# A deformable-convolution block: the first norm's input loaded in four separate slots, and that norm one slot sooner

## The chip, the cores and the metric

The kernel runs on one core of a Trainium2 chip. The core has five engines that run side by side, each with its own instruction stream: TensorE (PE: matmuls and transposes), VectorE (DVE), ScalarE (ACT), GpSimd (POOL, here used to issue indirect gathers) and SyncE (SP, here used to issue plain DMA transfers). They wait for each other through semaphores. The metric is the device time of one execution, in microseconds (us).

## The reference, cut to what matters

The input x has 16 images of 512 channels on 32 x 32 pixels. Two residual blocks follow each other, each with a group norm (32 groups, no affine part) in front:

```
x = x + conv3x3_grouped(gn(x))        # 8 groups of 64 channels, then a
                                      # transpose(group, channel, pixel -> group, pixel, channel)
                                      # read again as 512 channels of 32 x 32
h   = relu(bn1(conv1x1(gn(x))))       # 512 -> 128 channels
off = conv3x3(h)                      # 18 channels: 9 taps, (dy, dx)
d   = deform_conv3x3(h, off)          # bilinear samples of h at tap + offset, then 128 -> 128
x = x + relu(bn3(conv1x1(bn2(d))))    # 128 -> 512
```

All in f32. The bilinear samples are addressed by data, so that they are gathered from memory.

## The kernel before, in words

The kernel is a software pipeline over images, written out by hand. A step t has 18 slots. In step t the first norm and the beginning of the grouped conv are done for image `new` = t + 2; the rest of the grouped conv, its shuffle, the second norm and the 1x1 conv into h for image `nxt` = t + 1; offset conv, sampling table and gathers for image t; and the last gathers, the out conv and the stores for image t - 1. There are 19 steps, t = -2 to 16. Small dictionaries (`SUMS`, `APPLY`, `MEAN2`, `OUT_CONV`, `STORE`, ...) say in which slot each piece stands. Each engine walks through the same steps and slots and executes what is its own, in that order; nothing but this order and the semaphores sets the time of a piece. `run` gives steps -2 to 1 and 14 to 16 as straight code and steps 2 to 13 as a loop of two rounds of six.

Names that the change and the prediction touch, with the lines of the kernel before:

- **x for the first norm.** `xc` holds one image as four quads of 128 channels, 512 KB each. SP issues all four loads at the start of a step (L302). The load of a quad waits until the previous image in `xc` is through with it (`norm1_done`). There is one `xc`, no second buffer.
- **First norm.** ACT sums x and its square for quad 0, 1, 2, 3 in slots 0, 2, 4, 5 (`sum1`, L429). PE averages over the groups in slot 6 (`mean1`, L864), DVE makes the variance in slot 8, ACT its root in slot 8, DVE the scale in slot 9. In slots 9, 11, 13, 15 ACT applies the norm and writes the f16 high part (L435, L442), and one slot after each DVE writes the f16 low part (`low1`, L641, in pairs).
- **Grouped conv and shuffle.** `group_conv` on PE (L820), copied by ACT (`conv_to_sbuf`, L414), transposed by PE (`shuffle`, L836), added to x by DVE (L651, into `xl`).
- **Second norm.** PE averages over groups in slots 11 and 13 (`mean2`, L876), at the head of the slot. DVE copies the product (L675) and makes the variance, ACT takes the root (L450).
- **Table.** For image t DVE forms differences of h at the end of slot 17 (L701 to L709). PE transposes them with h into nine tiles in slots 0 to 3 (L910), ACT copies each to one of three buffers (L481), SP stores it to the table in memory (L312, 256 KB).
- **Gathers.** 18 chunks an image, four gathers each (L364 on POOL), in a ring of three chunk buffers. POOL starts an image's gathers when all nine of its table tiles are stored. DVE interpolates chunk c in slot c + 7 (L601, L609 gives `val`), so that chunk 11 and later fall in the next step; PE transposes `val` a slot later (L788), ACT copies the transpose (`valT`, L392), PE multiplies it one slot on (L797).
- **Out conv.** For image t - 1 in slots 9 to 16: PE (`out_conv`, L805, into PSUM bank 7), ACT's relu into one of two buffers (L403), DVE adds the residual (L616), SP stores quads in slots 11, 13, 15, 17 (L322) and loads x again in shuffled order into the freed buffer (L295).
- **Start.** ACT prepares the batch-norm constants in slot 10 of step -2 (L387) and waits at the end of that step until DVE has folded them.

## Time and profile before

| | |
|---|---|
| median of 3 runs | 2052.86 us (2027.26 to 2071.38) |
| profiled execution | 2031.64 us, span 2029.8 us |
| mean granted clock of TensorE in it | 0.92 |
| PE busy | 82% of the span |
| DVE, POOL, ACT busy | 70%, 60%, 47% |
| memory traffic | 446.68 MB, mean 220 GB/s |

In the timeline a row stands for one or more equal instructions that follow each other; at its end stands in brackets how long the engine had been idle before it, and what ended that.

### The profile page before, as it was taken

What the parts mean: (1) busy time and instruction counts of PE and PEld (TensorE: products, weight loads), DVE (VectorE), ACT (ScalarE), POOL (GpSimd) and SP (SyncE); (2) the same over time, 40 slices, a digit from 0 to 9 for tenths busy, and PEclk for the clock granted to TensorE, in tenths of its full rate; (3) what the DMA queues carried; (4) which work ended last, traced back from release to release, by engine and by line L of the source; (5) the groups of instructions that cost most, each with busy time, mean ns of one, the idle gap of its engine ahead of it and who ended that gap; (6) DMA issues with size and microseconds to landing.
All of it is one profiled execution on the core that took longest, in us unless ns stands there. A gap on an engine that the chain in (4) does not pass through costs nothing.

```text
span 2029.8 us, 30610 instructions
## 1 busy us (share of the span) xinstructions
PE 1655.9 (82%) x9504; PEld 789.7 (39%) x9504; DVE 1423.5 (70%) x3577; ACT 951.5 (47%) x1411; POOL 1212.9 (60%) x1160
## 2 busy tenths in 40 slices
PE   4878888888988888888887888888888988877545
PEld 2434444344444434444443444434344443433211
DVE  5557677686877777686776768677776767766553
ACT  6645354454545545454643555455454545423221
POOL 0046666666666666666665666566666676666762
PEclk9989899999999999998999999999999898998875
DMA  7266778696787968777786877869687786767773
GB/s 216 63 196 198 217 209 272 185 284 198 220 273 206 293 187 273 199 225 256 203 267 185 254 221 221 265 201 285 194 262 211 212 271 188 230 199 223 217 213 108
DMA packets 161423, 446.68 MB, mean 220 GB/s; under 512 B 26598, under 2 KB 27238, under 8 KB 161254
## 3 DMA queue, kind: packets, MB, share of 16 engines
q0 software_dynamic: 92160, 302.06, 51.2%
q1 hardware_dynamic: 69094, 142.58, 22.3%
q8 instruction: 80, 1.31, 0.3%
q14 instruction: 89, 0.73, 0.1%
HBM read 373.23 MB, written 71.30 MB: 219 GB/s over the span
## 4 chain that ended last, share of the span: by engine, by line
PE 38%; issue 20%; DVE 13%; another core or an unknown queue 10%; ACT 8%; POOL 5%; DMA 4%; SPq 1%; ACTq 0%; DVEq 0%; POOLq 0%
PE bank L820 14%; PE bank L797 6%; POOL sb_rows L364 5%; PE bank L788 4%; DVE sb_rows L601 4%; PE bank L805 3%; PE bank L889 3%; DVE sb_val L609 3%; PE bank L910 2%; DMA sb_xc<-x 2%; DVE sb_split L641 2%; ACT sb_split L442 2%; ACT sb_norm L429 2%; PE bank L836 2%
## 5 line engine op out<-in xcount | busy, mean ns | idle before, releaser
L364 POOL DMA_INDIRECT sb_rows<-table,sb_ridx x1152 | 1208.6, 1049 | 762.5 <-issue 424.9
L820 PE MATMUL bank<-sb_split,sb_wg 128*64 128x512 f16 x4608 | 621.5, 399 | 106.2 <-issue 93.8
L601 DVE SCALAR_TENSOR_TENSOR sb_rows<-sb_rows,sb_frac 128x256 f32<-128x256 f32 x1152 | 499.9, 480 | 192.4 <-DMA sb_rows<-table,sb_ridx 169.3
L820 PEld LDWEIGHTS bank<-sb_split,sb_wg 128*64 128x64 f16 x4608 | 263.7, 112 | 432.0 <-issue 265.1
L609 DVE SCALAR_TENSOR_TENSOR sb_val<-sb_rows,sb_frac 128x128 f32<-128x128 f32 x1152 | 328.8, 347 | 28.3 <-PE bank L788 11.2
L797 PE MATMUL bank<-sb_valT,sb_wd 128*128 128x512 f32 x576 | 341.2, 676 | 2.2 <-issue 2.1
L788 PE MATMUL bank<-sb_eye_sb,sb_val 128*128 128x128 f32 x1152 | 201.8, 300 | 138.2 <-ACT sb_valT L392 75.5
L392 ACT ACTIVATE sb_valT<-bank 128x512 f32<-128x512 f32 x288 | 173.6, 603 | 230.2 <-remote 149.0
L414 ACT ACTIVATE sb_conv_sb<-bank,sb_bias 128x512 f32<-128x512 f32 x128 | 146.9, 1147 | 219.6 <-remote 119.3
L788 PEld LDWEIGHTS bank<-sb_eye_sb,sb_val 128*128 128x128 f32 x1152 | 132.7, 150 | 299.4 <-issue 258.7
L403 ACT ACTIVATE sb_res<-bank,sb_bn_t,sb_bn_s 128x512 f32<-128x512 f32 x128 | 99.5, 777 | 303.7 <-remote 168.7
L651 DVE TENSOR_TENSOR sb_xl<-bank,sb_xl 128x512 f32<-128x512 f32 x128 | 88.3, 690 | 180.9 <-remote 93.2
L805 PE MATMUL bank<-sb_mid,sb_w 128*64 128x512 f32 x512 | 156.6, 683 | 30.7 <-ACT sb_res L403 17.6
L429 ACT ACTIVATE sb_norm<-sb_xc 128x1024 f32<-128x1024 f32 x128 | 134.9, 1054 | 83.0 <-DMA sb_xc<-x 74.8
L641 DVE TENSOR_TENSOR sb_split<-sb_norm,sb_split 64x1024 f16<-64x1024 f32 x128 | 157.0, 1227 | 17.1 <-ACT sb_split L442 11.3
L442 ACT ACTIVATE sb_split<-sb_xc,sb_gs 64x1024 f16<-64x1024 f32 x128 | 158.0, 1235 | 1.7
L616 DVE TENSOR_TENSOR sb_xl<-sb_res,sb_xl 128x512 f32<-128x512 f32 x128 | 88.1, 688 | 98.6 <-ACT sb_res L403 56.2
L481 ACT ACTIVATE sb_table_sb<-bank 128x512 f32<-128x512 f32 x144 | 85.6, 596 | 150.3 <-remote 61.9
L889 PE MATMUL bank<-sb_xl,sb_w_norm 64*128 64x512 f32 x512 | 126.6, 616 | 1.8 <-ACT sb_w_norm L459 1.7
L797 PEld LDWEIGHTS bank<-sb_valT,sb_wd 128*128 128x128 f32 x576 | 94.7, 206 | 65.8 <-issue 62.3
L836 PE MATMUL bank<-sb_eye_sb,sb_conv_sb 128*128 128x128 f32 x512 | 83.8, 290 | 40.6 <-ACT sb_conv_sb L414 36.6
L852 PE MATMUL bank<-sb_h_split,sb_wo 128*64 128x512 f16 x576 | 93.6, 416 | 1.8 <-issue 1.6
(76 smaller groups left out, 1065.8 us busy)
## 6 DMA issues: line engine op xcount, KB each, us to landing
table<-sb_table_sb SPq DMA_DIRECT2D x144, 256.0 KB
sb_xc<-x SPq DMA_DIRECT2D x64, 512.0 KB
sb_xl<-x SPq DMA_DIRECT2D x128, 256.0 KB
out<-sb_xl SPq DMA_DIRECT2D x128, 256.0 KB
sb_rows<-table,sb_ridx POOLq DMA_INDIRECT x1152
sb_rows<-w_group SPq DMA_DIRECT2D x8, 288.0 KB, 9.2
sb_wd<-w_def SPq DMA_DIRECT2D x1, 576.0 KB
sb_w<-w_in SPq DMA_DIRECT2D x1, 512.0 KB
```

The lines of the kernel that those rows point to most:

```text
L364: pool.indirect_dma_start(out=rows[:, (c % RING) * PER + i, :], out_offset=None, in_=tables[u % 2], in_offset=bass.IndirectOffsetOnAxis(ap ...
L392: nc.scalar.activation(valT[:, c % 2, :], valT_ps[:, :], ACT.Copy).then_inc(val_out, 1)
L429: nc.scalar.activation(norm1[:, :], xc[:, q, :], (ACT.Identity, ACT.Square)[n], accum_out=sums1[:, n, q:q + 1]).then_inc(sums_done, 1)
L442: nc.scalar.activation(plane(split1[p, 2 * q + e, :], 1, 1, HEIGHT), xc[p, q, :].rearrange("p (r c) -> p r c", c=WIDTH), ACT.Identity, bia ...
L601: op = nc.vector.scalar_tensor_tensor(r[:, 0:2 * CH], r[:, 2 * CH:4 * CH], frac[:, parity, half * PER + i, k, 0:1], r[:, 0:2 * CH], ALU.mu ...
L609: op = nc.vector.scalar_tensor_tensor(val[:, c % 2, i * CH:(i + 1) * CH], r[:, CH:2 * CH], frac[:, parity, half * PER + i, k, 1:2], r[:, 0 ...
L641: nc.vector.tensor_tensor(plane(split1[o, 2 * q + e, :], 1, 1, HEIGHT), norm1[p, :].rearrange("p (r c) -> p r c", c=WIDTH), plane(split1[p ...
L788: op = nc.tensor.transpose(valT_ps[:, i * CH:(i + 1) * CH], val[:, c % 2, i * CH:(i + 1) * CH], eye_sb[:, :])
L797: nc.tensor.matmul(def_ps[:, :], wd[:, k * CH:(k + 1) * CH], valT[:, c % 2, :], start=k == 0, stop=k == TAPS - 1).then_inc(def_done, 1)
L805: op = nc.tensor.matmul(out_ps[64 * half:64 * half + 64, :], w2[:, g * GIN:(g + 1) * GIN], mid[:, half, :], start=True, stop=True)
L820: op = nc.tensor.matmul(pair_ps[half][64 * e:64 * e + 64, :], wg[:, 2 * q + e, k, part * GIN:(part + 1) * GIN], plane(split1[:, 2 * q + e, ...
L889: op = nc.tensor.matmul(pair_ps[half][:, :], w1_norm[p, g * CH:(g + 1) * CH], xl[p, (u + 1) % XBUFS, g, :], start=g == 0, stop=g == GROUPS ...
```

## The change

Five edits, all in the order of work or in a buffer; what is computed stays the same.

1. The four x loads of an image leave the start of the step. Quad 0 goes to slot 14 and quad 1 to slot 17 of the step before; quads 2 and 3 go to slots 1 and 2 of the step itself. For the first two images all four stay where they were. SP's steps are written out instead of looped.
2. Variance, root and scale of the first norm come one slot sooner (8, 8, 9 to 7, 7, 8), as do the applies (9, 11, 13, 15 to 8, 10, 12, 14), and with them `low1` on DVE.
3. `mean2` stands behind the slot's `group_conv` and transposes instead of ahead of them.
4. The out conv of the last image alternates between bank 7 and bank 0, and group g waits for the relu of g - 2 instead of g - 1.
5. The batch-norm constants are prepared in slot 12 instead of 10, and ACT's wait for DVE's part moves from the end of step -2 to slot 16 of step -1.

```diff
-        BATCH_NORMS = 10
+        BATCH_NORMS = 12
...
+        LOAD_X, LOAD_X_LATE = {14: 0, 17: 1}, {1: 2, 2: 3}
...
-        MEAN1, VAR1, ROOT1, SCALE1 = 6, 8, 8, 9
-        APPLY = {9: 0, 11: 1, 13: 2, 15: 3}
+        MEAN1, VAR1, ROOT1, SCALE1 = 6, 7, 7, 8
+        APPLY = {8: 0, 10: 1, 12: 2, 14: 3}
...
+        def out_bank(g, last):
+            return pair_ps[0] if last and g % 2 else out_ps
...
-                if a1:
+                def load_x(image, q):
+
+                    sp.wait_ge(norm1_done, count(3 * QUADS, image, 3 * (q + 1 - QUADS)))
+                    sp.dma_start(xc[:, q, :], x[bass.ds(image, 1), q].rearrange("a p n -> (a p) n"))\
+                      .then_inc(xc_loaded[q], 16)
+
+                if a1 and not a2:
                     for q in range(QUADS):
...
+                        load_x(new, q)
...
+                    if a1 and new + 1 < IMAGES and s in LOAD_X:
+                        load_x(new + 1, LOAD_X[s])
+                    if a1 and a2 and s in LOAD_X_LATE:
+                        load_x(new, LOAD_X_LATE[s])
...
-            run(sp, step)
+            for t in range(-2, IMAGES + 1):
+                step(t, t % CYCLE, t >= 1, 0 <= t < IMAGES, -1 <= t < IMAGES - 1, t < IMAGES - 2)
...
-            def relu_out(image, g):
+            def relu_out(image, g, last):
...
-                    if a1 and not a2 and s == SLOTS - 1:
+                    if a2 and not b and s == H_SLOT:
                         act.wait_ge(bn_chain, 4)
...
-            def out_conv(image, g):
+            def out_conv(image, g, last):
...
-                pe.wait_ge(relu_done, count(GROUPS, image, g))
+                if last and g == 1:
+                    pe.wait_ge(h_done, count(2, image, 2))
+                pe.wait_ge(relu_done, count(GROUPS, image, g - last))
...
-                    if a2 and s in MEAN2:
-                        mean2(MEAN2.index(s))
                     if s < SLOTS - 1:
                         offsets_and_table(s, 0)
...
                         transpose_values(image, c)
+                    if a2 and s in MEAN2:
+                        mean2(MEAN2.index(s))
```

How the order on three engines changes. First SP's queue over one step (t = 1, which is straight code in both; the steps after it have the same order), from the head of the step. `sb_xc<-x` are the loads for the first norm, `table` the tile stores, `sb_xl<-x` the shuffled loads. Before:

```order
L302 DMA sb_xc<-x 128x1024 x4
L312 DMA table<-sb_table_sb 128x512 x9
L295 DMA sb_xl<-x 64x2x512 x2
L322 DMA out<-sb_xl 64x2x512 x2
L295 DMA sb_xl<-x 64x2x512 x2
L322 DMA out<-sb_xl 64x2x512 x2
```

After the change, from the end of the step before:

```order
L305 DMA sb_xc<-x 128x1024
L299 DMA sb_xl<-x 64x2x512 x2
L333 DMA out<-sb_xl 64x2x512 x2
L299 DMA sb_xl<-x 64x2x512 x2
L305 DMA sb_xc<-x 128x1024
L333 DMA out<-sb_xl 64x2x512 x2
L319 DMA table<-sb_table_sb 128x512 x4
L305 DMA sb_xc<-x 128x1024
L319 DMA table<-sb_table_sb 128x512 x3
L305 DMA sb_xc<-x 128x1024
L319 DMA table<-sb_table_sb 128x512 x2
```

Two loads now stand among the stores and shuffled loads of the step before, and two between the fourth and fifth and between the seventh and eighth tile store.

Second, DVE at the end of step t = 1 (slots 15 to 17): L616 is the residual, L695 the bias of h, L651 the add of the shuffled conv, L601 and L609 the interpolation of a chunk, L641 `low1` and L701 the first difference for the table. Before:

```order
L616 TENSOR_TENSOR sb_xl<-sb_res,sb_xl 128x512
L695 TENSOR_SCALAR sb_h_bias<-bank,sb_bn_s,sb_bn_t 128x1
L651 TENSOR_TENSOR sb_xl<-bank,sb_xl 128x2x256
L601 SCALAR_TENSOR_TENSOR sb_rows<-sb_rows,sb_frac 128x256 x4
L609 SCALAR_TENSOR_TENSOR sb_val<-sb_rows,sb_frac 128x128 x4
L616 TENSOR_TENSOR sb_xl<-sb_res,sb_xl 128x512
L641 TENSOR_TENSOR sb_split<-sb_norm,sb_split 64x32x32 x2
L651 TENSOR_TENSOR sb_xl<-bank,sb_xl 128x2x256
L601 SCALAR_TENSOR_TENSOR sb_rows<-sb_rows,sb_frac 128x256 x4
L609 SCALAR_TENSOR_TENSOR sb_val<-sb_rows,sb_frac 128x128 x4
L616 TENSOR_TENSOR sb_xl<-sb_res,sb_xl 128x512
L701 TENSOR_TENSOR sb_diff<-sb_h_sb 128x1186
```

After (the same instructions with L628, L707, L663, L613, L621, L653 and L713):

```order
L628 TENSOR_TENSOR sb_xl<-sb_res,sb_xl 128x512
L653 TENSOR_TENSOR sb_split<-sb_norm,sb_split 64x32x32 x2
L707 TENSOR_SCALAR sb_h_bias<-bank,sb_bn_s,sb_bn_t 128x1
L663 TENSOR_TENSOR sb_xl<-bank,sb_xl 128x2x256
L613 SCALAR_TENSOR_TENSOR sb_rows<-sb_rows,sb_frac 128x256 x4
L621 SCALAR_TENSOR_TENSOR sb_val<-sb_rows,sb_frac 128x128 x4
L628 TENSOR_TENSOR sb_xl<-sb_res,sb_xl 128x512
L663 TENSOR_TENSOR sb_xl<-bank,sb_xl 128x2x256
L613 SCALAR_TENSOR_TENSOR sb_rows<-sb_rows,sb_frac 128x256 x4
L621 SCALAR_TENSOR_TENSOR sb_val<-sb_rows,sb_frac 128x128 x4
L628 TENSOR_TENSOR sb_xl<-sb_res,sb_xl 128x512
L713 TENSOR_TENSOR sb_diff<-sb_h_sb 128x1186
```

The last pair of `low1` has moved ahead of one chunk's interpolation, from slot 16 to slot 15.

Third, PE at the very end (the out convs of the last image). Before, all 16 matmuls go to one bank:

```order
L788 MATMUL bank4<-sb_eye_sb,sb_val 128x128 x4
L797 MATMUL bank6<-sb_valT,sb_wd 128x512 x2
L805 MATMUL bank7<-sb_mid,sb_w2 64x512 x16
```

After, they alternate (four pairs of these rows, of which two stand here):

```order
L800 MATMUL bank4<-sb_eye_sb,sb_val 128x128 x4
L809 MATMUL bank6<-sb_valT,sb_wd 128x512 x2
L819 MATMUL bank7<-sb_mid,sb_w2 64x512 x2
L819 MATMUL bank0<-sb_mid,sb_w2 64x512 x2
L819 MATMUL bank7<-sb_mid,sb_w2 64x512 x2
L819 MATMUL bank0<-sb_mid,sb_w2 64x512 x2
```

The order is the same; only the bank of every second group has changed.

## Rows read from the trace of the kernel before

**Rows 1.** The page: span; busy time of each engine, its share, instructions.

```profile
span 2029.8 us, 30610 instructions
...
PE 1655.9 (82%) x9504; PEld 789.7 (39%) x9504; DVE 1423.5 (70%) x3577; ACT 951.5 (47%) x1411; POOL 1212.9 (60%) x1160
```

**Rows 2.** The page: the chain that ended last, shares of the span by engine.

```profile
PE 38%; issue 20%; DVE 13%; another core or an unknown queue 10%; ACT 8%; POOL 5%; DMA 4%; SPq 1%; ACTq 0%; DVEq 0%; POOLq 0%
```

**Rows 3.** Who waited for the x loads of L302: us in total, times.

```profile
  ACT sb_norm L429: 81.2, 13
```

**Rows 4.** Chain of waits, in time order, x loads of steps 10 and 13: start, us.

```profile
1269.35 8.15 DMA sb_xc<-x
...
1626.68 5.49 DMA sb_xc<-x
```

**Rows 5.** Timeline, head of step 6: start, us, engine, line; in brackets idle before, releaser.

```profile
793.09 0.64 PE L852 MATMUL bank<-sb_h_split,sb_wo 128*64 128x512 f16 x4
...
794.07 1.14 DVE L609 SCALAR_TENSOR_TENSOR sb_val<-sb_rows,sb_frac 128x128 f32<-128x128 f32 x4
...
797.09 1.06 ACT L429 ACTIVATE sb_norm<-sb_xc 128x1024 f32<-128x1024 f32 x1 [8.17 <-DMA sb_xc<-x]
...
798.87 1.08 PE L788 MATMUL bank<-sb_eye_sb,sb_val 128*128 128x128 f32 x4 [5.15 <-ACT sb_valT L392]
```

**Rows 6.** Timeline, PE at the heads of steps 2, 10 and 13.

```profile
327.93 0.63 PE L788 MATMUL bank<-sb_eye_sb,sb_val 128*128 128x128 f32 x4 [1.08 <-ACT sb_valT L392]
...
1279.46 1.08 PE L788 MATMUL bank<-sb_eye_sb,sb_val 128*128 128x128 f32 x4 [5.62 <-ACT sb_valT L392]
...
1634.13 0.63 PE L788 MATMUL bank<-sb_eye_sb,sb_val 128*128 128x128 f32 x4 [2.74 <-ACT sb_valT L392]
```

**Rows 7.** Timeline of DVE at the end of step 5, ahead of rows 5.

```profile
776.66 0.69 DVE L651 TENSOR_TENSOR sb_xl<-bank,sb_xl 128x512 f32<-128x512 f32 x1 [2.80 <-remote]
...
780.74 2.48 DVE L641 TENSOR_TENSOR sb_split<-sb_norm,sb_split 64x1024 f16<-64x1024 f32 x2
...
787.23 1.38 DVE L701 TENSOR_TENSOR sb_diff<-sb_h_sb 128x1186 f32<-128x1186 f32 x1
```

**Rows 8.** Windows, last low1 to differences, two steps: us, DVE busy, PEclk, DMA, GB/s.

```profile
783.22:787.22 4.00, 3.94 (x10) 1.00 0.89 241
1261.70:1267.33 5.63, 4.03 (x11) 1.00 0.95 250
```

**Rows 9.** Windows, 12 step heads: busy PE PEld DVE ACT POOL, PEclk, DMA, GB/s.

```profile
326.00:333.00 7.00, 5.92 (x39) 3.06 (x37) 5.03 (x15) 4.93 (x10) 5.48 (x6) 1.00 1.03 387
...
797.00:804.00 7.00, 5.13 (x16) 2.48 (x17) 5.75 (x19) 4.73 (x9) 2.48 (x4) 0.52 0.96 359
...
1633.00:1640.00 7.00, 5.87 (x38) 3.21 (x39) 3.49 (x10) 4.57 (x10) 5.48 (x6) 1.00 1.01 402
sum 84.00, PE 64.91 PEld 32.33 DVE 53.16 ACT 53.35 POOL 58.38; mean PE 5.41 PEld 2.69 DVE 4.43 ACT 4.45 POOL 4.86
```

**Rows 10.** Timeline, the last out convs: PE.

```profile
2019.01 1.98 PE L805 MATMUL bank<-sb_mid,sb_w 128*64 128x512 f32 x4 [0.88 <-ACT sb_res L403]
```

**Rows 11.** Timeline, start of step -1: PE.

```profile
45.93 5.80 PE L820 MATMUL bank<-sb_split,sb_wg 128*64 128x512 f16 x36 [3.89 <-ACT sb_conv_sb L414]
```

**Rows 12.** Timeline, second norm in step 5: DVE's copy of mean2, ACT's root.

```profile
757.86 0.16 DVE L675 COPY sb_gs<-bank 128x4 f32<-128x4 f32 x1 [0.82 <-remote]
...
761.73 0.28 ACT L450 ACTIVATE sb_gs<-sb_gs,sb_eps_sb 128x2 f32<-128x2 f32 x1
```

**Rows 13.** Timeline, step 6: seventh table copy, ninth store, quad 3's sum, first gather.

```profile
814.02 0.60 ACT L481 ACTIVATE sb_table_sb<-bank 128x512 f32<-128x512 f32 x1 [1.49 <-remote]
...
818.63 0.32 SPq L312 DMA_DIRECT2D table<-sb_table_sb  x1
...
823.66 1.06 ACT L429 ACTIVATE sb_norm<-sb_xc 128x1024 f32<-128x1024 f32 x1
...
825.25 0.94 POOL L364 DMA_INDIRECT sb_rows<-table,sb_ridx  x1 [0.30 <-issue]
```

More of the change, by code:

```diff
@@ L296, in load_shuffled @@
                                      src.rearrange("a (e c) n -> (a c) e n", e=2)).then_inc(xl_loaded[q], 16)
-                if a1:
+                def load_x(image, q):
[3 more added lines that the diff above has]
+                if a1 and not a2:
                     for q in range(QUADS):
-                        sp.wait_ge(norm1_done, count(3 * QUADS, new, 3 * (q + 1 - QUADS)))
-                        sp.dma_start(xc[:, q, :], x[bass.ds(new, 1), q].rearrange("a p n -> (a p) n"))\
-                          .then_inc(xc_loaded[q], 16)
+                        load_x(new, q)
                 if a1 and not a2:
@@ L398, in deform_out @@
                                      scale=bn_s[:, 1:2]).then_inc(d_out, 1)
-            def relu_out(image, g):
+            def relu_out(image, g, last):
                 act.wait_ge(out_done, count(GROUPS, image, g + 1))
                 act.wait_ge(sum_done, count(GROUPS, image, g - 1))
-                nc.scalar.activation(res[:, g % 2, :], out_ps[:, :], ACT.Relu, bias=bn_t[:, 2 + g:3 + g],
+                nc.scalar.activation(res[:, g % 2, :], out_bank(g, last)[:, :], ACT.Relu, bias=bn_t[:, 2 + g:3 + g],
                                      scale=bn_s[:, 2 + g:3 + g]).then_inc(relu_done, 1)
@@ L490, in step @@
                     if tail and s - 1 in OUT_CONV:
-                        relu_out(t - 1, OUT_CONV[s - 1])
+                        relu_out(t - 1, OUT_CONV[s - 1], not b)
                     if s == 0 and a2:
@@ L798, in deform @@
                                  stop=k == TAPS - 1).then_inc(def_done, 1)
-            def out_conv(image, g):
+            def out_conv(image, g, last):
                 if g == 0:
                     pe.wait_ge(d_out, count(2, image, 2))
-                pe.wait_ge(relu_done, count(GROUPS, image, g))
+                if last and g == 1:
+                    pe.wait_ge(h_done, count(2, image, 2))
+                pe.wait_ge(relu_done, count(GROUPS, image, g - last))
                 for half in (0, 1):
-                    op = nc.tensor.matmul(out_ps[64 * half:64 * half + 64, :], w2[:, g * GIN:(g + 1) * GIN],
+                    op = nc.tensor.matmul(out_bank(g, last)[64 * half:64 * half + 64, :], w2[:, g * GIN:(g + 1) * GIN],
                                           mid[:, half, :], start=True, stop=True)
@@ L964, in step @@
                     if tail and s in OUT_CONV:
-                        out_conv(t - 1, OUT_CONV[s])
+                        out_conv(t - 1, OUT_CONV[s], not b)
                     offsets_and_table(s, 3)
```

## The prediction

> **What bounds the kernel now.** I read the busy times first, then the shares of the chain, then who waits for x, then one step on the timeline. PE is busy for 1655.9 of 2029.8 us (82%), DVE for 70%, no other engine for more than 60% [rows 1]. In the chain of waits PE holds 38%, 20% is issue and the rest is spread over all engines [rows 2]: no single engine sets the time, the steps lose some microseconds at several places. A step lasts 119 us (three steps lie between two x loads of the chain, (1626.68 − 1269.35) / 3 [rows 4]), a slot 6.6. A place is worth money only if PE stands there, and if what PE waits for then moves too.
>
> One such place recurs: the head of a step. SP issues the four x loads there, ACT's sum1 wants quad 0 at once and in step 6 waits 8.17 us for it [rows 5]. ACT takes its work in order, so the copy of the transposed chunk (L392) stands behind that sum, and PE's next transposes (L788) start at 798.87 in place of 793.73 (793.09 + 0.64), where PE's work before them ended [rows 5]. Over the kernel ACT waits 81.2 us for x, 13 times, one of them at the start [rows 3]; the other 12 are the heads of steps 2 to 13. PE's waits there I took one by one: 1.08 in the first (step 2), 5.62 in the longest (step 10), 2.74 in the last [rows 6], 43 us together.
>
> **The change, part by part.**
>
> *x quad 0 at slot 14 and quad 1 at slot 17 of the step before.* They are on their way four and three slots, some 26 and 20 us, before their sums; a load of x took 5.49 to 8.15 us with all four in the ring [rows 4]. On SP neither waits: low1 has let go of their quads at slots 9 and 11. So ACT's wait goes. It is worth neither 81 us nor 43, since DVE is late next. The val that L788 transposes in step 6 was done at 794.07 + 1.14 = 795.21 [rows 5], when PE was free already. L788 could start there: 798.87 − 795.21 = **3.66 us**. The same subtraction gives 1.05 in step 2, 4.10 in step 10, 1.22 in step 13, and **27 us** over the 12. Quads 0 and 1 now travel among the gathers of the end of the step. I cost that at nothing, since DVE works there on chunks that were gathered some slots earlier. If that cover is gone, 1 MB at the 359 GB/s seen after the wait [rows 9] is 2.9 us a step, 35 in all, less the time it no longer takes at the head.
>
> *The first norm one slot sooner.* On DVE the last pair of low1 (L641, 2.48 us) moves from slot 16 to 15, out of the stretch that ends in the differences (L701 at 787.23 [rows 7]) and in the val of above. In that stretch DVE has no idle time worth the name in nine of 14 steps, as in step 6 (3.94 of 4.00 us busy), and at most 1.60, in step 10 (4.03 of 5.63) [rows 8]. So val is done 2.48 us sooner less that idle time: 14 × 2.48 = 34.7, less 6.5 of idle time, less some 2 where PE's own table transposes end last: another **26 us**, 53 with the first term. The two need each other, since with the x wait in place ACT would hide DVE's gain. In slot 15 the 2.48 us are covered: DVE stood idle for 2.80 us there before L651 [rows 7]. If that cover is gone, the term is nothing. ACT's applies move to the even slots, beside the second norm's own; ACT is busy for 47% of the span [rows 1]. The variance and its root now follow PE's mean by one slot in place of two. I take 0 for both, and bound them by 1 us a step, 14.
>
> *mean2 behind group_conv and transposes.* The product reaches PE later by up to 18 matmuls of L820 (36 took 5.80 us [rows 11], so 2.9) and one group of transposes (1.08 [rows 5]): 4.0 at worst, in a stretch of slow clock. DVE took its result at 757.86 and ACT came to its root at 761.73 [rows 12], 3.9 later. The cover is as long as the delay: 0, with 1 us a step as the bound if ACT comes sooner than that.
>
> *The last out convs in two banks.* L805 takes 1.98 us, then waits 0.88 for the relu of its bank [rows 10], before each of the last seven. With two banks it runs through: 7 × 0.87 = **6 us**, up to 10 if the clock, at its lower level there, rises.
>
> *Startup.* PE stood for 3.89 us before the conv at 45.93, because ACT's first conv copy stood behind a wait for the batch-norm constants [rows 11]; that wait moves one step on. I take **5 us** (3.89, and 1 for the copies that queued behind it), bounds 3 and 6. The SP loop written out: 0, its work per step is the same.
>
> *Clock.* In the 7 us about the end of the wait PE's granted clock is 0.52 in step 6, after PE had stood for 5.15 us; in steps 2 and 13, with 1.08 and 2.74, it is 1.00 [rows 9]. The mean of the 12 is 0.73 and PE is busy for 64.91 us in them [rows 9]: the full clock would give 64.91 × 0.27 = 17 us at most. Some heads with long waits keep most of the clock, and not all of PE's time is on the path: **5 us**, bounds 0 and 17.
>
> *Quads 2 and 3 among the table stores.* Quad 3 goes out behind the seventh table store, whose copy ends at 814.62; its sum comes at 823.66 [rows 13], 9 us for a load that took 5.49 to 8.15. Quad 2, behind the fourth, has longer. But stores five to nine now stand behind x on SP's ring. The ninth is issued at 818.63 and the first gather from the new table starts at 825.25 [rows 13], 6.6 us later. No row shows how a table store fares behind an x quad. Bounds: 0 (it lands beside it) and 8.15 a step (all of the longest load). I take the lower end with 0.5 us a step, **6 us lost** over 12, since half of the x traffic that fills the DMA engines after the wait (a share of 0.96 in step 6 [rows 9]) has left.
>
> The Trainium skill (DMA: Bandwidth & Descriptors, section Queues, rings and completion order) has the descriptors of one queue row consumed in ring order on each DMA engine. This speaks against the placing: the ninth store would pay for what is left of quad 3 ahead of it. By it the term would go toward the upper end, which is the third rival.
>
> **The sum:** −27 − 26 − 6 − 5 − 5 + 6 = −63 against the profiled run of 2031.6 us: 1969. The median of the runs shown, 2052.9, is 21 above the profiled run, the lowest, 2027.3, is 4 below it; I add half of the 21: **1980**.
>
> **Rivals.**
>
> 1. *The stall moves to the first gather.* PE's transposes come sooner, but POOL's gathers of the new image wait for the ninth table store, and half of the 53 us is handed back: 1980 + 27 = 2007. For it speak the 6.6 us above; against it that DVE reads a chunk slots after its gather, so that a late first one may be absorbed.
> 2. *The change doesn't do what it says.* Quad 3 lands after its sum wants it and ACT waits in slot 5 in place of slot 0. It takes a landing of over 9 us; the longest was 8.15, with 2 MB in the ring. Then only tail, startup and part of DVE's gain stay, some 20 us, and no clock: 2031.6 − 20, and half of the 21: 2022 to 2030.
> 3. *Slower: table stores stand behind x.* The ninth store waits for all of quad 3, 8.15 us at worst; its slack is 6.6 less its own landing, of which the nearest row is a load's 5.49, so 1. The first gather comes up to 7 late, and where quad 2 delays store five as well, ACT's copies stand for a free table buffer, 1 more: 8 × 12 = 96, against gains of 69 (the sum without its loss). That is +27: 2069 in the terms of the forecast. It decides from 69 / 12 = 5.75 us a step. Against it: at 359 GB/s [rows 9] 512 KB pass in 1.5 us.
> 4. *Better.* All 17 us of the clock come back and the tail runs at the upper level, 16 more: 1980 − 16 = 1964, and nothing is lost to the table, 1958.
>
> **Numbers.** Forecast 0.52, with a range of its own from 1955 to 2005; rival 1 0.24, rival 2 0.09, rival 3 0.07, rival 4 0.08. The range goes from 1940 (rival 4 without the 10 added for the median, and the 8 us between its two values) to 2035 (above rival 2). 2% of the median is 41 us, about what runs from 2027 to 2071 let one tell from no change; faster means below 2012. There lie nearly all of the forecast, all of rival 4 and a part of rival 1: 0.49 + 0.08 + 0.05 = 0.62. Slower is rival 3, 0.07; 0.31 is left for within 2%.
>
> **What the trace after would show.** No wait of sum1 for x at the head of a step, none above 1 us at slots 4 and 5. PE's waits before the transposes of slot 0 under 1 us in most steps, against 43 us in 12. The last pair of low1 a slot ahead of the differences. The last out convs every 2.0 us. A step of 114 to 115 us. Wrong would be: sum1 waiting for quad 2 or 3; a gather of POOL released by a table store; L481 waiting for a stored tile; PE waiting for the same transposes as long as before, now behind DVE or a gather; or steps of 119 us still, with PE's waits in other slots.

## The result, and the profile after

Over 37 runs of each on the same chips the changed kernel takes 2016.6 us (median, 1997.9 to 2038.5) and the kernel before 2039.8 us (2021.6 to 2071.4). The ratio is 0.9887, with a 95% interval of 0.9866 to 0.9907: 23 us faster, where 63 to 73 were forecast. The direction was right and the size was three times too large. The time lies inside the stated range, above the forecast's own 1955 to 2005, between the first rival (2007) and the second (2022 to 2030).

The profiled execution took 2026.1 us, 9.5 above its kernel's median, and that of the kernel before 2031.6, 8.2 below its own, so that the two profiles differ by 5.5 us and not by 23. Its span is 2024.3 us. Span, busy time and the chain of the page, to be read against [rows 1, 2]:

```profile
span 2024.3 us, 30014 instructions
...
PE 1661.9 (82%) x9504; PEld 795.0 (39%) x9504; DVE 1422.9 (70%) x3577; ACT 953.9 (47%) x1411; POOL 1191.3 (59%) x1160
...
PE 45%; issue 17%; another core or an unknown queue 14%; ACT 10%; DVE 6%; POOL 4%; DMA 3%; SPq 0%; ACTq 0%; POOLq 0%; DVEq 0%
```

The busy shares of the engines haven't moved. Who waits for the x loads now (us in total, times), against [rows 3]:

```profile
  ACT sb_norm L441: 2.2, 1
```

Only the wait at the start is left of 81.2 us. The timeline at the head of step 6 (start, us, engine, line), which answers to [rows 5, 7]:

```profile
774.51 2.55 DVE L653 TENSOR_TENSOR sb_split<-sb_norm,sb_split 64x1024 f16<-64x1024 f32 x2
...
788.17 1.39 DVE L713 TENSOR_TENSOR sb_diff<-sb_h_sb 128x1186 f32<-128x1186 f32 x1
...
792.03 1.04 ACT L441 ACTIVATE sb_norm<-sb_xc 128x1024 f32<-128x1024 f32 x1
...
795.03 1.14 DVE L621 SCALAR_TENSOR_TENSOR sb_val<-sb_rows,sb_frac 128x128 f32<-128x128 f32 x4
...
796.22 0.66 PE L800 MATMUL bank<-sb_eye_sb,sb_val 128*128 128x128 f32 x4 [0.76 <-DVE sb_val L621]
```

No wait stands at ACT's sum any more, and the last pair of low1 is a slot ahead of the differences. PE's transposes at 796.22 are those that waited for 5.15 us before [rows 5]; 0.76 us is left, and DVE's val ends it. (By the program they belong to slot 1, chunk 11, although the prediction speaks of slot 0; the transposes of slot 0 itself, at 787.93 before, had no wait.) PE's waits before these transposes, taken one by one over the 12 steps, are 6.8 us in all, against 42.6 before. So this local step did what was forecast. Yet the 12 steps are not shorter: in the two profiled executions a step lasts 118.9 us before and 119.3 after. A second profile of the changed kernel (e17 below) has 117.8, so that 1 us a step is not told apart, but the forecast 4 to 5 us are. PE's waits in these 12 steps, by what ended them (us, times, longest), before:

```profile
PE bank L820 <- issue: 66.3, 101, 1.8
PE bank L788 <- ACT sb_valT L392: 48.9, 27, 5.6
PE bank L836 <- ACT sb_conv_sb L414: 27.4, 10, 5.7
PE bank L788 <- issue: 19.3, 11, 4.6
```

and after:

```profile
PE bank L834 <- issue: 67.3, 98, 2.4
PE bank L850 <- issue: 24.0, 22, 1.8
PE bank L850 <- ACT sb_conv_sb L426: 21.7, 5, 7.9
PE bank L800 <- ACT sb_valT L404: 15.6, 13, 2.6
...
PE bank L809 <- ACT sb_mid L409: 8.5, 7, 1.9
```

The wait for L392's copy fell by 33 us. In its place came issue time before L850 (24.0), waits for ACT at L809 and others; the sum over all rows of this view is 201 us before and 201 after. Where it went is seen in a table worked out from the trace: the mean time between PE's transposes of one slot and of the next, over steps 2 to 13, and PE's idle time.

| us per step | slots 0, 1 | slots 2, 3 | the other 14 | step | PE idle |
|---|---|---|---|---|---|
| before | 15.0 | 13.7 | 90.2 | 118.9 | 16.4 |
| changed | 10.3 | 18.2 | 90.9 | 119.3 | 16.3 |

Slots 0 and 1 got 4.7 us shorter, slots 2 and 3 got 4.4 longer. What happens there in step 6:

```profile
802.71 0.49 PE L924 MATMUL bank<-sb_eye_sb,sb_diff 128*128 128x128 f32 x3
...
808.30 0.39 PE L834 MATMUL bank<-sb_split,sb_wg 128*64 128x512 f16 x1 [0.94 <-issue]
...
809.73 0.38 PE L834 MATMUL bank<-sb_split,sb_wg 128*64 128x512 f16 x1 [1.05 <-issue]
...
811.12 0.58 PE L834 MATMUL bank<-sb_split,sb_wg 128*64 128x512 f16 x1 [1.02 <-issue]
...
812.64 0.94 POOL L376 DMA_INDIRECT sb_rows<-table,sb_ridx  x1 [0.30 <-issue]
813.26 0.59 PE L834 MATMUL bank<-sb_split,sb_wg 128*64 128x512 f16 x1 [1.55 <-issue]
813.97 0.60 ACT L493 ACTIVATE sb_table_sb<-bank 128x512 f32<-128x512 f32 x1 [8.63 <-remote]
815.35 3.08 PE L834 MATMUL bank<-sb_split,sb_wg 128*64 128x512 f16 x11 [1.50 <-issue]
...
820.26 1.03 POOL L376 DMA_INDIRECT sb_rows<-table,sb_ridx  x1 [6.67 <-PE bank L800]
```

Two things are to be seen. PE's conv matmuls, which otherwise follow each other in some 0.11 us, come one in 1.4 us (0.7 us for each weight load and each matmul), with no wait on a semaphore that the profile shows. I call this a slow stretch. Counted as all steps of 0.5 to 1.5 us between successive weight loads and matmuls of the conv, the slow stretches of the 12 steps add up to 100 us before and 111 after, and in slots 2 and 3 to 7 before and 27 after. In the second profile of the changed kernel (e17) these are 85 and 26: the total isn't told apart, the growth in slots 2 and 3 is. And ACT's copy of a table tile starts at 813.97 although its matmuls (802.71) were done at 803.2. It starts 0.4 us after the end of POOL's last gather (812.64 + 0.94 = 813.58), and from 815.35 on PE's matmuls follow each other without such steps.

In these two profiles the change gained outside the 12 steps. From the start to slot 0 of step 2 it is 319.4 before and 316.2 after, and from slot 0 of step 14 to the end 283.3 and 276.1. The last out convs, which answer to [rows 10]:

```profile
2010.26 7.82 PE L819 MATMUL bank<-sb_mid,sb_w 128*64 128x512 f32 x32 [0.87 <-ACT sb_mid L409]
```

They take 7.8 us for all eight groups, 20.8 before; of these 13 us the last steps as a whole keep 7. Where the rest of the median's 23 us lies isn't shown by the two profiles. PE's granted clock is 1.00 in this stretch, the upper level, where it was 0.57 on average from 2001 to 2024 us in the kernel before.

### The profile page after: what moved, and what is told of

It reads as the page before. It is cut to its first block, busy times and chain, and to the rows that moved or that the text cites. A ratio compares the mean times of both kernels' runs of the same rounds, so it can differ in the third digit from the quotient of the medians.

```text
span 2024.3 us, 30014 instructions
## 1 busy us (share of the span) xinstructions
PE 1661.9 (82%) x9504; PEld 795.0 (39%) x9504; DVE 1422.9 (70%) x3577; ACT 953.9 (47%) x1411; POOL 1191.3 (59%) x1160
## 4 chain that ended last, share of the span: by engine, by line
PE 45%; issue 17%; another core or an unknown queue 14%; ACT 10%; DVE 6%; POOL 4%; DMA 3%; SPq 0%; ACTq 0%; POOLq 0%; DVEq 0%
PE bank L834 17%; PE bank L809 7%; PE bank L800 5%; POOL sb_rows L376 4%; PE bank L819 4%; PE bank L903 4%; ACT sb_split L454 3%; PE bank L924 3%; PE bank L866 2%; DVE sb_rows L613 2%; PE bank L850 2%; DMA sb_rows<-table,sb_ridx 2%; ACT sb_norm L441 1%; ACT sb_valT L404 1%
## 5 line engine op out<-in xcount | busy, mean ns | idle before, releaser
L376 POOL DMA_INDIRECT sb_rows<-table,sb_ridx x1152 | 1187.1, 1030 | 791.3 <-issue 425.7
L834 PE MATMUL bank<-sb_split,sb_wg 128*64 128x512 f16 x4608 | 631.6, 403 | 109.3 <-issue 97.3
L613 DVE SCALAR_TENSOR_TENSOR sb_rows<-sb_rows,sb_frac 128x256 f32<-128x256 f32 x1152 | 497.7, 481 | 163.4 <-DMA sb_rows<-table,sb_ridx 125.9
L621 DVE SCALAR_TENSOR_TENSOR sb_val<-sb_rows,sb_frac 128x128 f32<-128x128 f32 x1152 | 328.9, 347 | 53.0 <-PE bank L800 28.2
L809 PE MATMUL bank<-sb_valT,sb_wd 128*128 128x512 f32 x576 | 343.8, 680 | 17.6 <-ACT sb_mid L409 10.0
L800 PE MATMUL bank<-sb_eye_sb,sb_val 128*128 128x128 f32 x1152 | 205.3, 304 | 94.2 <-issue 51.6
L800 PEld LDWEIGHTS bank<-sb_eye_sb,sb_val 128*128 128x128 f32 x1152 | 133.3, 150 | 277.5 <-issue 240.4
L663 DVE TENSOR_TENSOR sb_xl<-bank,sb_xl 128x512 f32<-128x512 f32 x128 | 88.2, 690 | 147.6 <-remote 69.7
L653 DVE TENSOR_TENSOR sb_split<-sb_norm,sb_split 64x1024 f16<-64x1024 f32 x128 | 157.1, 1227 | 16.4 <-ACT sb_split L454 11.3
L819 PE MATMUL bank<-sb_mid,sb_w 128*64 128x512 f32 x512 | 151.2, 665 | 15.9 <-ACT sb_res L415 13.6
L850 PE MATMUL bank<-sb_eye_sb,sb_conv_sb 128*128 128x128 f32 x512 | 87.3, 292 | 57.2 <-issue 28.5
L628 DVE TENSOR_TENSOR sb_xl<-sb_res,sb_xl 128x512 f32<-128x512 f32 x128 | 88.4, 691 | 64.7 <-ACT sb_res L415 45.8
L809 PEld LDWEIGHTS bank<-sb_valT,sb_wd 128*128 128x128 f32 x576 | 95.5, 207 | 83.2 <-issue 79.0
L850 PEld LDWEIGHTS bank<-sb_eye_sb,sb_conv_sb 128*128 128x128 f32 x512 | 63.9, 154 | 74.5 <-issue 44.1
```

The costliest lines, as they stand in the source:

```text
L376: pool.indirect_dma_start(out=rows[:, (c % RING) * PER + i, :], out_offset=None, in_=tables[u % 2], in_offset=bass.IndirectOffsetOnAxis(ap ...
L613: op = nc.vector.scalar_tensor_tensor(r[:, 0:2 * CH], r[:, 2 * CH:4 * CH], frac[:, parity, half * PER + i, k, 0:1], r[:, 0:2 * CH], ALU.mu ...
L621: op = nc.vector.scalar_tensor_tensor(val[:, c % 2, i * CH:(i + 1) * CH], r[:, CH:2 * CH], frac[:, parity, half * PER + i, k, 1:2], r[:, 0 ...
L653: nc.vector.tensor_tensor(plane(split1[o, 2 * q + e, :], 1, 1, HEIGHT), norm1[p, :].rearrange("p (r c) -> p r c", c=WIDTH), plane(split1[p ...
L800: op = nc.tensor.transpose(valT_ps[:, i * CH:(i + 1) * CH], val[:, c % 2, i * CH:(i + 1) * CH], eye_sb[:, :])
L809: nc.tensor.matmul(def_ps[:, :], wd[:, k * CH:(k + 1) * CH], valT[:, c % 2, :], start=k == 0, stop=k == TAPS - 1).then_inc(def_done, 1)
```

## The experiments

Each run is told by its ratio to the kernel before on the same chip (95% interval), since the same kernel's median differed from chip to chip (2026 to 2045 us). The changed kernel is at 0.9887; on one chip by itself it was at 0.9936 (e17), so that 0.5% between runs of different chips says little. e1 to e4 ran on one chip, e5 to e8 on another, e9 to e11 on a third, e12 to e15 on that of e1, and e16 to e18 on a fourth.

**The parts by themselves.** e1 puts the four loads back at the head of the step (`load_x` for all four quads ahead of the slots, and none in slots 14, 17, 1, 2) in the changed kernel; e2 takes the loads alone into the kernel before; e3 the sooner norm alone:

```diff
-        MEAN1, VAR1, ROOT1, SCALE1 = 6, 8, 8, 9
-        APPLY = {9: 0, 11: 1, 13: 2, 15: 3}
+        MEAN1, VAR1, ROOT1, SCALE1 = 6, 7, 7, 8
+        APPLY = {8: 0, 10: 1, 12: 2, 14: 3}
```

e4 is the changed kernel with almost nothing left of the loads:

```diff
-                    sp.dma_start(xc[:, q, :], x[bass.ds(image, 1), q]...
+                    few = PIX if isinstance(image, int) and image < 2 else 8
+                    sp.dma_start(xc[:, q, 0:few], x[bass.ds(image, 1), q, :, 0:few]...
```

> The changed kernel with all four x loads back at the head of the step; the norm one slot sooner, mean2, tail and startup stay changed. Theory F (the forecast's sum, merely too large: the wait at the head is worth something and the sooner norm needs it gone): the x wait returns, 2028 to 2036. Theory G (PE gives back later in the step what it wins at the head, in stretches where its instructions come 0.7 us apart): 2020 to 2030, PE's waits at the head of the step return (some 40 us in 12 steps), the slow stretches of slots 2, 3 and 15 shrink from 43 us to under 20. Theory P (one part of the change costs, the other gains; here the sooner norm costs): 2045 or more.

> The kernel before with the x loads of the change and nothing else of it. Theory F: the first term of the forecast alone, cut to the size of what was measured: 2020 to 2030. Theory G: 2025 to 2038, no wait for x at the head, but steps of 118 to 119 us still, with slow stretches of PE grown in the slots behind the loads. Theory P (the sooner norm costs): 2000 to 2012, faster than the whole change.

> The kernel before with the first norm one slot sooner and nothing else. By the forecast it gains nothing as long as ACT waits for x at the head: 2036 to 2044. Theory P: 2048 or more. If it is below 2030, the sooner norm gains without the x loads, and the forecast's statement that both need each other is wrong.

> The changed kernel, in which the x loads for the first norm bring 8 of 1024 pixels of each channel from the third image on (the norm then works on stale data; every instruction and every wait stays). Theory D (the traffic of the moved loads is what costs: it delays gathers, stores or PE's instructions wherever it stands): 1960 to 1990, and PE's slow stretches of slots 2, 3 and 15 shrink from 43 us to under 15. Theory G without the loads as its cause: 2008 to 2018, and the slow stretches stay.

| run | ratio to before | wait for x, us | PE's wait at the transposes of above, 12 steps |
|---|---|---|---|
| e1, loads at the head | 0.9891 (0.9866 to 0.9915) | 49.4 | 27.7 |
| e2, loads alone | 1.0004 (0.9969 to 1.0038) | 2.1 | 16.1 |
| e3, norm alone | 0.9938 (0.9915 to 0.9961) | 57.0 | 32.7 |
| e4, hardly any x | 0.9845 (0.9796 to 0.9895) | 2.2 | 8.2 |

The move of the loads is worth nothing that can be measured: with it (changed) and without it (e1) the ratio is the same, and alone (e2) it is 1.0004, though the wait for x is gone and PE's waits at these transposes fall from 42.6 to 16.1 us, by the very 27 us of the forecast. Nor does x's traffic matter much: e4 is 0.4%, some 9 us, below the changed kernel, and the intervals allow 20 below to 2 above. So theory D, which asked for 27 us or more, falls; a collision of the moved loads that costs less than that isn't excluded. The sooner norm gains 0.6%, 12 us, by itself, which the forecast had excluded; e1 against e3 leaves 0.5%, 10 us, to tail, startup and mean2. A part that costs (theory P) isn't there.

e1 fits none of its expectations: its ratio, taken of the 2039.8 us of the kernel before, is 2018 us, below all three ranges, and by the count of above its slow stretches in slots 2 and 3 are 33 us, not fewer than the 27 of the changed kernel. So slots 2 and 3 are slow also where less was won at the head, and theory G fails in this form. What stays is the sum: slots 0 to 3 take 28.7 us a step before, 28.4 in the changed kernel, and 30.3, 30.6 and 28.2 in e1, e2 and e3.

**PE's instructions or PE's work?** e5 puts instructions that do nothing where PE waits, e6 shifts PE's program, e7 leaves work out where the slow stretches are, e8 makes the gathers small:

```diff
+                    for _ in range(48 if s == 10 and a2 else 0):
+                        nc.tensor.nop()
```
```diff
+            for _ in range(64):
+                nc.tensor.nop()
             run(pe, step)
```
```diff
-                for k in range(TAPS):
+                for k in (0, TAPS - 1) if n in (6, 7) else range(TAPS):
```
```diff
-  out=rows[:, (c % RING) * PER + i, :], ..., in_=tables[u % 2],
+  out=rows[:, (c % RING) * PER + i, 0:ROW if wide else 64], ...,
+  in_=tables[u % 2] if wide else tables[u % 2].rearrange("r (k c) -> (r k) c", c=64),
```

> The changed kernel with 48 instructions that do nothing on PE in each step, ahead of the shuffle of slot 10, where PE waits for ACT anyway (2.5 us a step). Theory I (the rate at which PE's instructions come is what sets the step: some 1190 instructions in 119 us, so that what is won at the head is paid later for the instructions themselves): 48 more are 4.8 us a step, ratio to the changed kernel 1.03 or more, some 2075. Theory W (work and waits of several engines set the step): 0 to 2 us a step, ratio at most 1.01, 2017 to 2035.

> The changed kernel with 64 instructions that do nothing once on PE, ahead of its first step, so that the 16 KB blocks in which its instructions are brought in begin elsewhere in the program. If PE's slow stretches hang on those blocks, they leave slots 2 and 15 for others, and the time moves with the slots they fall in: 2000 to 2035. If they hang on the work around them (dense conv matmuls, gathers, loads), they stay in slots 2, 3 and 15, at some 40 us in 12 steps, and the time is that of the changed kernel within 0.5%.

> The changed kernel with 8 of 36 instead of 36 matmuls in the grouped conv pieces 6 and 7 (slots 2 and 3; 28 matmuls or some 3.4 us of PE work a step are left out). If PE's own work sets the time of slots 0 to 3, the kernel is 45 to 55 us faster than the changed one (ratio 0.975). By theory I, 56 instructions fewer a step are 5.6 us, 85 us or more (0.958). If another engine or a transfer sets the time there, so that PE only waits elsewhere, under 15 us (above 0.993).

> The changed kernel with gathers of 256 B instead of 2 KB a row (the interpolation works on stale data beside them; every instruction and every wait stays). If the traffic of the gathers is what slows PE's instructions, the slow stretches (110 us in 12 steps) fall under 30 us and the time to 1900 or less. If a gather's way from POOL to DVE sets the short slots, PE's waits for val go and the time falls to 1900 to 1960, the slow stretches stay. If PE's work alone sets the time, above 1990.

Measured: e5 0.9898 (0.9859 to 0.9937), e6 0.9904 (0.9860 to 0.9949), e7 0.9876 (0.9810 to 0.9942), e8 0.9874 (0.9790 to 0.9958). None can be told from the changed kernel. Theory I falls with e5: 4% more instructions on PE cost nothing. The slow stretches stay in slots 2, 3 and 15 in e6 (82 us there when steps of 0.5 to 1.5 us on any one line of PE are counted, 68 and 63 in the two profiles of the changed kernel, 15 in the kernel before), so they don't hang on where a block of instructions begins. (The Trainium skill, Runtime: NRT & Kernel Launch, section Instruction fetch mechanics, has the crossing of such a block mostly hidden; e6, at 0.9904, agrees.) e8 rules out that the bytes of the gathers set the time: an eighth of them, and a time that can't be told from the changed kernel's, though DVE's waits for gathers fall from 126 to 71 us. Its slow stretches are 63 us by the first count, against 111 and 85, so that the bytes may have a part in them. Its expectation gave a time above 1990 to PE's work alone; e7 excludes that.

e7 speaks most clearly. A step has 28 matmuls less and is as long as before: slots 0 and 1 take 10.3 us, slots 2 and 3 still 18.4, and PE's idle time rises from 16.3 to 18.6 us a step. Its step 6:

```profile
797.37 0.49 PE L924 MATMUL bank<-sb_eye_sb,sb_diff 128*128 128x128 f32 x3
...
806.96 1.00 POOL L376 DMA_INDIRECT sb_rows<-table,sb_ridx  x1 [0.30 <-issue]
...
810.43 0.60 ACT L493 ACTIVATE sb_table_sb<-bank 128x512 f32<-128x512 f32 x1 [10.00 <-remote]
811.08 0.48 PE L924 MATMUL bank<-sb_eye_sb,sb_h_sb 128*128 128x128 f32 x1 [7.52 <-ACT sb_table_sb L493]
811.45 1.03 POOL L376 DMA_INDIRECT sb_rows<-table,sb_ridx  x1 [3.49 <-remote]
```

PE has finished the tile at 797.9, ACT copies it at 810.43, and meanwhile PE, ACT and POOL all come to stand. The trace records when PE's semaphore updates arrive; for seven updates in PE's order, the end of the matmul and the arrival:

```
valT_done 796.71 -> 799.81    off_done  797.28 -> 805.47    tile_done 797.86 -> 810.41
def_done  799.47 -> 810.50    tile_done 799.91 -> 810.56    conv_done 800.46 -> 810.62
valT_done 803.56 -> 810.68
```

They arrive in order, up to 12.6 us late, and the last five within 0.3 us, 2.5 us after the end of POOL's last gather (807.96). Such bursts (three or more updates of PE within 0.45 us) come 58 times in steps 2 to 13 of the kernel before and 68 times in the changed one (not every update has a record). Every one comes while POOL stands, 0.8 to 2.7 us after the end of its last gather; POOL stands in 18 to 20% of the time. In the second profile of the changed kernel it is 74 of 74. POOL may stand because it waits for these very updates; but that they come so soon after its last gather, however long they have been due, speaks for the pause as what lets them out. Before POOL's first gather (113 us) there is no slow stretch, though PE runs dense convs there: of the 457 steps between two conv matmuls there in the changed kernel none is over 0.43 us. This made theory Q: while POOL issues gathers, PE's updates come out late and PE itself is slowed; POOL stops only when its own wait for PE or DVE isn't met; so runs of gathers and pauses set the step, and what PE does in between matters little.

**Fewer gathers, and other pauses.** e9 and e10 leave one of four gathers of each chunk out, in the changed kernel and in the kernel before; e11 takes POOL's wait for PE away:

```diff
+                        if i == PER - 1 and not (isinstance(t, int) and t == 0 and c < RING):
+                            continue
                         pool.indirect_dma_start(
```
```diff
-                        if i == 2:
-                            pool.wait_ge(valT_done, count(CHUNKS, t, c - 2))
-                            pool.sem_inc(pool_passed, 1)
```

> The changed kernel with three of the four gathers of each chunk (the fourth group of pixels is interpolated from stale rows; all else stays, and DVE's and PE's work with it): 54 gathers an image instead of 72. Theory Q (POOL paces the step: 72 gathers of 1.25 us are 90 us, and the rest are pauses in which PE's held-back semaphore updates come out, 0.7 to 2.7 us after POOL's last gather in every one of the bursts seen): 18 gathers fewer are up to 22 us a step; the time falls by 100 to 350 us, and PE's slow stretches (110 us in 12 steps) shrink at least by a quarter. Theory W (PE, ACT and DVE and their waits set the step, POOL follows them): ratio to the changed kernel above 0.985, less than 30 us.

> The kernel before with three of the four gathers of each chunk, as the run above. If POOL hides what the change removes, the change is worth more once POOL is relieved: this one stands 40 us or more above the run above (the forecast's 53 us of the head, and 11 of start and tail). If the change's terms were simply smaller than forecast, it stands 15 to 30 us above it, as with four gathers.

> The changed kernel without POOL's wait for PE's transposes ahead of the third gather of a chunk (the wait for DVE's val, which guards the rows, stays). Theory Q: POOL's runs get longer, its pauses move to the wait for val, and PE's updates are held back for longer at a time: 2010 to 2060, no gain of more than 1%. If POOL is merely late because of this wait and holds nothing up by itself, 1960 to 2000.

Measured: e9 0.8534 (0.8463 to 0.8605), 1731 us; e10 0.8776 (0.8700 to 0.8851), 1776 us; e11 1.0578 (1.0493 to 1.0663). Against the changed kernel a quarter fewer gathers is worth 0.9887 − 0.8534, 13.5% or some 275 us, of the 18 × 1.25 × 16 = 360 that POOL no longer issues, and far above the 30 us of theory W; PE's work is all still there. (These kernels leave out POOL's issue, the transfers and DVE's wait for them together; e8 speaks against bytes and DVE's wait, but POOL's issue and the handling of the rows in the transfers aren't told apart.) The page of e9:

```profile
span 1741.5 us, 29729 instructions
...
PE 1554.4 (89%) x9504; PEld 761.0 (44%) x9504; DVE 1407.5 (81%) x3577; ACT 956.1 (55%) x1411; POOL 945.9 (54%) x875
...
PEclk9998999999999999999999999999999999999988
```

PE is now busy for 89%, its idle time in a step is 6.5 us in place of 16.3, the slow stretches are 45 us in place of 111 and 85, and the granted clock is 0.97 on average in place of 0.92. Between e10 and e9 the whole change is worth 44 us (some 20 either way by the intervals), twice as much as with four gathers. e11 shows the other side. POOL's waits, first in the changed kernel:

```profile
POOL sb_rows L376 <- PE bank L800: 199.5, 73, 8.2
POOL sb_rows L376 <- remote: 159.8, 72, 3.9
...
POOL sb_rows L376 <- DMA table<-sb_table_sb: 0.3, 1, 0.3
```

and in e11:

```profile
POOL sb_rows L373 <- DVE sb_val L618: 305.6, 78, 8.9
POOL sb_rows L373 <- DMA table<-sb_table_sb: 122.6, 13, 13.3
```

Without its wait for PE, POOL stands no less: 428 us for DVE's val and for the new image's table, where it stood 359 for PE, by name or as "remote". The kernel is 7% slower than the changed one, 2144 us and so above the expected 2010 to 2060, and its slow stretches are 144 us. This fits POOL's wait as a pause that lets PE's updates out; that the missing pauses cost the 7% is argued and not shown.

**The forecast's terms with POOL relieved, and the place of the pause.** e12 and e13 are e2 and e3 with three gathers. e14 and e15 change POOL's wait:

```diff
-                            pool.wait_ge(valT_done, count(CHUNKS, t, c - 2))
+                            pool.wait_ge(valT_done, count(CHUNKS, t, c - 1))
```
```diff
-                        if i == 2:
+                        if i == 0:
```

> The kernel before with the x loads of the change alone, and three of four gathers a chunk (as in e10). Where POOL no longer paces, the forecast's first term should show: 20 to 30 us less than e10's 1776 (1746 to 1756). If the x wait is hidden by something else than POOL as well, 1770 to 1780.

> The kernel before with the first norm one slot sooner alone, and three of four gathers a chunk. The forecast says that it gains nothing while ACT waits for x: 1770 to 1780. The full kernel's run e3 (12 us gained with the x wait in place) says that it gains by itself: 1755 to 1767.

> The changed kernel, in which POOL waits ahead of the third gather for PE's transposes one chunk later than before (c - 2 instead of c - 3). If PE's updates are held back as long as POOL issues gathers, shorter runs help: PE's slow stretches fall below 80 us in 12 steps, 1985 to 2010. If POOL then loses its lead and PE waits for val instead: 2030 or more.

> The changed kernel, in which the same wait stands ahead of the first gather of a chunk instead of the third, so that POOL can run four gathers after it. The wait is met sooner by two gathers (2.5 us) of a chunk's work: if POOL's runs get longer by that, the time lies between that of the changed kernel and e11's (2020 to 2080, ratio to before 1.00 to 1.03); if only the number of pauses counts, as before, within 0.5% of the changed kernel.

Measured: e12 0.8790 (0.8719 to 0.8861), e13 0.8758 (0.8688 to 0.8829), against 0.8776 of e10 and 0.8534 of e9. Neither part alone gains anything that can be told from e10; both together, with tail and startup, gain 2.4%. This fits the forecast's statement that each needs the other, but doesn't show it, with intervals of 0.7% and two chips. With some 16 us for tail and startup taken off, about 28 of the 44 us belong to the two terms, where 53 were forecast; in the profiles the 12 steps are 104.1 us in e10 and 102.9 in e9, 14 us in all. The expectation of e12 (20 to 30 us from the loads alone) missed.

e14 is at 1.0080 (1.0032 to 1.0128). Its slow stretches did shrink, to 38 us, but POOL lost its lead: PE's wait for val (`PE bank L800 <- DVE sb_val`) is 96.8 us in place of 15.8. I read this as two things that work against each other, runs of gathers that slow PE and a POOL that is late. e15 is at 0.9810 (0.9706 to 0.9915), against the expectation no slower than the changed kernel. Three more runs were made, with e15's kernel (e16), the changed kernel (e17) and the wait ahead of the second gather (e18) on one chip:

> The kernel of e15 again, beside the changed kernel and e18 on one chip. If its gain over the changed kernel is real, its ratio to the kernel before is 0.976 to 0.985 and lies below that of e17; if e15 was chance, 0.986 to 0.992.

> The changed kernel itself, for the comparison on one chip: 0.9887 of the kernel before, 0.986 to 0.991.

> The changed kernel with POOL's wait ahead of the second gather. Between e16 and e17 if the place of the wait matters evenly: 0.980 to 0.988.

Measured: e16 0.9857 (0.9814 to 0.9900), e17 0.9936 (0.9906 to 0.9967), e18 0.9882 (0.9837 to 0.9926). In medians these are 2001, 2019 and 2007 us. All three lie above their expected ranges, e17, the changed kernel itself, by the most. The kernel with POOL's wait at the head of the chunk is faster than both kernels of this case: by 0.8% of the changed one, one line of code. The order e16, e18, e17 is that of the wait's place, though neighbours can't be told apart. POOL's runs between two pauses did get longer, as e15's expectation feared: 7.8 and 7.6 gathers on average in e15 and e16, 6.7 and 7.1 in the two profiles of the changed kernel. But POOL stands for 17% of the time there, and for 18 to 20% in those. So the length of the runs by itself isn't the measure.

## Why the prediction was right and wrong

- **The x wait goes, DVE is late next:** right. ACT's wait fell from 81.2 to 2.2 us and PE's at these transposes from 42.6 to 6.8; with the loads alone (e2) to 16.1.
- **27 us for it and 26 for the sooner norm:** these are the steps that failed. They counted PE's waiting at the head of the step as time of the kernel. By e2 the first is worth 0 (−6 to +8 us), though the 27 us of waits went; by e3 the second is worth 12 alone. The error lies in "a place is worth money only if PE stands there": PE stood there, but POOL's runs and pauses set when the step ends, and what PE won in slots 0 and 1 it lost in slots 2 and 3, to slow stretches and waits. The second term was too large in its own place as well: the sooner norm took 9 to 10 us of PE's waits at these transposes (16.1 to 6.8, 42.6 to 32.7), not 26. With POOL relieved the two terms come to 14 us by the profiles and 28 by the medians, of their 53. Why the sooner norm gains 12 us alone with four gathers wasn't found. The prediction had named this outcome among its signs of being wrong: steps of 119 us still, with PE's waits in other slots.
- **Each needs the other:** wrong with four gathers (e3); with three e12 and e13 fit it, without showing it.
- **Tail, 6 us:** too small. It gained 13 in the profiled run, above the bound of 10: the granted clock rose from 0.57 to 1.00, and PE ran through, busy for 7.76 of the 7.82 us. In the second profile of the changed kernel, at a clock of 0.82 there, it gained 11.
- **Startup, 5 us:** 3.2 to slot 0 of step 2 (4.2 in the second profile), near its lower bound of 3.
- **Clock, 5 us:** right at the head (0.75 in slot 1 before, 0.99 after), and lost again in slot 3 (1.00 before, 0.85 after). Its sum over the step is 0.944 and 0.942: worth 0.
- **Quads 2 and 3 among the stores, 6 us lost:** 0. ACT had no wait for quad 2 or 3, and POOL waited 0.3 us in all for a table store. The third rival didn't come about: quad 3 was in time and the ninth store too. Nor did the delay that the prediction drew from the ring order of the Trainium skill (DMA: Bandwidth & Descriptors, section Queues, rings and completion order).
- **mean2 at 0:** not measured by itself; it is within the 10 us between e1 and e3.
- **The rivals:** none had the mechanism. The second had the size nearly right (some 20 us gained), but quad 3 wasn't late. The first, with half of the 53 handed back, would have left 36 to 46 us; what was won at the head was indeed handed back, but nearly all of it, in slots 2 and 3 of the same step, and not at the first gather of an image. None of them named POOL's gathers as the pace. That the time fell into the stated range is luck.

The page had shown what was missed. POOL is busy for 60%, but between two gathers stand 0.30 us that the page doesn't count as busy, as in the row of the first gather [rows 13]: 72 gathers of 1.25 us are 90 of the 119 us of a step, and much of the rest is POOL waiting for PE (163.9 us in the whole run) or for "remote" (162.4), 20 us a step.

## What to carry to other kernels

An idle stretch of the busiest engine is not yet time of the kernel: before counting it, ask what would have to end sooner for the whole loop to be shorter, and try it with a kernel that leaves work out (e7, e9) rather than one that moves it. An engine that issues transfers back to back is busy in the gaps between them too; count its instructions times their cadence. Where several pieces of work can be removed from a loop without any change of its length, something that none of them touches sets the pace.

## What the runs showed of the hardware

While POOL issued gathers (128 rows each, one in 1.25 us), PE's semaphore updates arrived up to 12.6 us after the end of their matmul and PE's instructions came 0.7 us apart; the updates then came out together, 0.8 to 2.7 us after POOL's last gather, in all 126 bursts of the two profiles. It is there with rows of 256 B as with 2 KB (e8: 77 bursts, 0.4 to 2.4 us after the last gather), and it shrinks with the number of gathers (slow stretches of 111 and 85 us with four, 45 with three). What in the chip holds the updates back isn't shown by these runs, nor whether it is POOL's issue or the transfers. It also follows that "remote" as the releaser of a wait was, in the places shown here, an update of PE that came late.
